# Graph attention front stage: z made on ScalarE, two banks for its turned tiles, slots of 8 chunks, three key banks

## The edit

ScalarE makes z as an Identity activation with scale rstd and bias -mean*rstd; GpSimd now adds EPS, makes the power and the bias, and VectorE only asks for it with its last statistics operation. The two parts of a turned z have a bank each and are turned one behind the other, both at the first chunk of a slot. A slot is 8 chunks long (8 and 9 in turn before), and both projections of a tile stand in its slot (at chunks 3 and 7) where the second stood at the start of the next. The bank for the second part comes from the key ring, which has 3 banks for 4. The steps behind the tiles stand 4 to 7 chunks earlier in the lists.

```diff
--- before.py
+++ after.py
@@ -29,7 +29,7 @@
 BD = 50
 BK = BD * NT
 NBK = N // BD
-KRING = 4
+KRING = 3
 ROUND = 1.5 * 2.0 ** 23
 ST = 128
 NS = (N + NEXP * (ST - 1)) // ST
@@ -240,6 +240,8 @@
         start_i = in_low(2980, P, EC).bitcast(I32)
         startf = in_low(3150, P, EC)
         tile_f = in_low(3320, P, EC)
+        shift_first = in_low(2936, P, NT)
+        low_mean_first = in_low(2948, P, NT)
         wdup = in_low(2590, DH, 4 * DH, "o (n c d) -> o n c d", n=2, c=2)
         attn = in_low(2846, 2 * H, DH)
         attnT = in_low(2910, DH, 2 * H)
@@ -260,10 +262,11 @@
         high = sb(s1, "high", [H, 1])
         least_of = sb(s1, "least_of", [H, 1])
         cd = sb(s1, "cd", [H, H + 1])
-        pzt = ps(s1, "pzt", [128, BANK])
+        pzt_banks = ps(s1, "pzt", [128, 2, BANK])
+        pzt = pzt_banks[:, 0, :]
         pf = ps(s1, "pf", [128, 3, BANK])
         pc = ps(s1, "pc", [128, KRING, BANK])
-        pct = pc[:, KRING - 1, :]
+        pct = pzt_banks[:, 1, :]
         s_w, s_e = sem("w_in"), sem("edges_in")
         s_const, s_ident, s_number = sem("constants"), sem("identity"), sem("numbers")
         s_et, s_ef, s_sd = sem("edge_transposed"), sem("edge_float"), sem("edges_by_lane")
@@ -276,11 +279,12 @@
         s_cd0, s_cb, s_dif = sem("bounds_on_diagonal"), sem("bounds_broadcast"), sem("score_differences")
         s_oh, s_ohf = sem("onehots"), sem("onehots_used")
         s_blk, s_one = sem("count_blocks_copied"), sem("ones_beside_products")
+        s_dev = sem("first_deviation_steps")
 
         n_const = 5
         FIRST = [min(c for c in range(EC) if any(x[0] == b for x in key_pieces(c))) for b in range(NBK)]
         LAST = [max(c for c in range(EC) if any(x[0] == b for x in key_pieces(c))) for b in range(NBK)]
-        SLOT_START = [(17 * k) // 2 for k in range(NT + 2)]
+        SLOT_START = [8 * k for k in range(NT + 2)]
 
         def slot_of(n):
 
@@ -679,12 +683,25 @@
                 nc.gpsimd.memset(FT[:, :, :, DH:DP], 1.0).then_inc(s_const, 1)
                 nc.gpsimd.memset(minus_half[:, :], -0.5).then_inc(s_const, 1)
                 pool.wait_ge(s_const, 3)
+
+                def first_deviation_of(t):
+
+                    answered[0] += 1
+                    pool.wait_ge(s_rq, answered[0])
+                    x, low_x = rstd[:, t:t + 1], low_mean_first[:, t:t + 1]
+                    nc.gpsimd.tensor_scalar(x, mv[:, t:t + 1, 1], EPS, None, ALU.add).then_inc(s_dev, 1)
+                    nc.gpsimd.tensor_scalar(low_x, mv[:, t:t + 1, 0], -1.0, None, ALU.mult).then_inc(s_dev, 1)
+                    pool.wait_ge(s_dev, 3 * t + 2)
+                    nc.gpsimd.tensor_tensor(x, x, minus_half[:, 0:1], ALU.pow).then_inc(s_dev, 1)
+                    pool.wait_ge(s_dev, 3 * t + 3)
+                    nc.gpsimd.tensor_tensor(shift_first[:, t:t + 1], low_x, x, ALU.mult).then_inc(s_ra, 1)
+
                 for t in range(3):
-                    answer_inverse_sqrt(pool, rstd[:, t:t + 1])
+                    first_deviation_of(t)
                 nc.gpsimd.memset(ones[:, :], 1.0).then_inc(s_const, 1)
                 nc.gpsimd.memset(onesr[:, :], 1.0).then_inc(s_const, 1)
                 for t in range(3, NT):
-                    answer_inverse_sqrt(pool, rstd[:, t:t + 1])
+                    first_deviation_of(t)
                 pool.wait_ge(s_out, 1)
                 pool.wait_ge(s_v, 1)
                 nc.gpsimd.memset(X_rows[:, 0, :, 6 * DP:6 * ROOM].bitcast(F32), 1.0).then_inc(s_one, 1)
@@ -778,10 +795,11 @@
                 def turn_z(i, part):
 
                     pe.wait_ge(s_z, i + 1)
-                    pe.wait_ge(s_ztc, 2 * i + part)
+                    if i:
+                        pe.wait_ge(s_ztc, 2 * i - 1 + part)
                     k0, k1 = ((0, 4), (4, 6))[part]
                     for k in range(k0, k1):
-                        ins = nc.tensor.transpose(pzt[:, (k - k0) * P:(k - k0 + 1) * P],
+                        ins = nc.tensor.transpose(pzt_banks[:, part, (k - k0) * P:(k - k0 + 1) * P],
                                                   Z[:, i % 2, k * 128:(k + 1) * 128], ident[0:P, 0:P])
                     ins.then_inc(s_zt, 1)
 
@@ -835,18 +853,17 @@
                         turn_projections()
                     if n == 11:
                         project_attention()
-                    if at == 0 and node_tile(k - 2) is not None:
-                        project(k - 2, 1)
                     if node_tile(k - 1) is not None:
                         if at == 0:
                             turn_z(k - 1, 0)
-                        if at == 2:
                             turn_z(k - 1, 1)
-                        if at == 4:
+                        if at == 3:
                             project(k - 1, 0)
-                    if n == 96:
+                        if at == 7:
+                            project(k - 1, 1)
+                    if n == 93:
                         scores_turned()
-                    if n == 108:
+                    if n == 102:
                         bounds_spread()
                     if n == 150:
                         pe.wait_ge(s_dif, 1)
@@ -1283,7 +1300,15 @@
                     act.wait_ge(s_zt, 2 * i + part + 1)
                     k0, k1 = ((0, 4), (4, 6))[part]
                     nc.scalar.copy(ZT_first[:, i % 2, k0:k1, :],
-                                   pzt[:, 0:(k1 - k0) * P].rearrange("p (k n) -> p k n", n=P)).then_inc(s_ztc, 1)
+                                   pzt_banks[:, part, 0:(k1 - k0) * P].rearrange("p (k n) -> p k n", n=P)).then_inc(s_ztc, 1)
+
+                def z_of(i):
+
+                    act.wait_ge(s_ra, i + 1)
+                    if i >= 2:
+                        act.wait_ge(s_zt, 2 * (i - 1))
+                    nc.scalar.activation(Z[:, i % 2, :], XR[:, i, :], ACT.Identity, bias=shift_first[:, i:i + 1],
+                                         scale=rstd[:, i:i + 1]).then_inc(s_z, 1)
 
                 def take(i, g):
 
@@ -1322,30 +1347,32 @@
                         spread = act.value_load(flag[0:1, 0:1], min_val=0, max_val=1)
                         act.sem_inc(s_ev, 2)
                         act.sem_inc(s_evf, 1)
-                    if at == 0 and node_tile(k - 2) is not None:
-                        take(k - 2, 1)
                     if node_tile(k - 1) is not None:
                         if at == 0:
                             copy_zt(k - 1, 0)
                         if at == 0 and k == 1:
                             take_attention()
-                        if at == 2:
+                        if at == 0:
                             copy_zt(k - 1, 1)
-                        if at == 4:
+                        if at == 3:
                             take(k - 1, 0)
-                    if n == 97:
+                        if at == 7:
+                            take(k - 1, 1)
+                    if at == 7 and node_tile(k) is not None:
+                        z_of(k)
+                    if n == 94:
                         copy_rows()
-                    if n == 118:
+                    if n == 111:
                         small_exps()
                         act.wait_ge(s_ex, 1)
                     for b in range(NBK):
                         if n == LAST[b] + 1:
                             copy_block(b)
-                    if 0 <= n - 119 < NT:
-                        products_of(0, n - 119)
-                    if n == 132:
+                    if 0 <= n - 112 < NT:
+                        products_of(0, n - 112)
+                    if n == 126:
                         products_high(act, 0, 0)
-                    if n == 146:
+                    if n == 140:
                         negated(act, 0, 0)
                 for b in range(NBK):
                     if LAST[b] == EC - 1:
@@ -1530,7 +1557,6 @@
             @block.vector
             def _(dve):
                 ch = steps_done.of(dve)
-                asked_at = {}
                 dve.wait_ge(s_number, 1)
                 ch.mark(nc.vector.tensor_copy(iota[:, :], iota_i))
                 dve.wait_ge(s_number, 2)
@@ -1555,17 +1581,8 @@
                 def scale(i):
 
                     ch.wait()
-                    ch(nc.vector.bn_aggr(mv[:, i, :], stats[:, i, :]))
-                    ch(nc.vector.tensor_scalar(rstd[:, i:i + 1], mv[:, i:i + 1, 1], EPS, None, ALU.add))
-                    asked_at[i] = ask_inverse_sqrt(dve)
-
-                def z_of(i):
-
-                    dve.wait_ge(s_ra, asked_at[i])
-                    if i >= 2:
-                        dve.wait_ge(s_zt, 2 * (i - 1))
-                    nc.vector.tensor_scalar(Z[:, i % 2, :], XR[:, i, :], mv[:, i, 0:1], rstd[:, i:i + 1],
-                                            ALU.subtract, ALU.mult).then_inc(s_z, 1)
+                    asked[0] += 1
+                    nc.vector.bn_aggr(mv[:, i, :], stats[:, i, :]).then_inc(s_rq, 1)
 
                 def onehots(c):
 
```

(12 more changed lines are left out.)

## The computation

```python
x = x + _L0_gnn_ref(_layernorm(x), src, dst, W, attn_l, attn_r, W_res)
x = x + _L0_ffn_ref(_layernorm(x)[None], ...)[0]       # routed experts
x = x + _L1_gnn_ref(_layernorm(x), ...)                 # two graph convolutions
x = x + _L1_ffn_ref(_layernorm(x)[None], ...)[0]

def _layernorm(x, eps=1e-05):
    return (x - mean(x)) / sqrt(var(x) + eps)

def _L0_gnn_ref(h, src, dst, W, attn_l, attn_r, W_res):  # H = 12 heads of 64
    ft = einsum('nhd,od->nho', h.reshape(n, H, 64), W)
    a1, a2 = sum(ft * attn_l, -1), sum(ft * attn_r, -1)
    e = leaky_relu(a1[src] + a2[dst], 0.2)
    w = exp(e - segment_max(e, dst)[dst])
    alpha = w / segment_sum(w, dst)[dst]
    agg = segment_sum(alpha[:, :, None] * ft[src], dst)
    return relu((agg + einsum('nhd,od->nho', h.reshape(n, H, 64), W_res)).reshape(n, 768))
```

## The kernel as it stood

| what | value |
|---|---|
| median of the timed runs | 951.33 us |
| profiled execution: own time, span in the trace | 952.42 us, 950.7 us |
| TensorE busy | 911.7 us (96%) |
| VectorE busy | 552.3 us (58%) |
| ScalarE busy | 298.1 us (31%) |
| GpSimd busy | 64.1 us (7%) |
| last count chunk of the front stage | about 118 us after the span's start |
| TensorE busy, 40 to 60 us, 120 to 140 us | 16.20 us, 20.00 us |
| VectorE busy, 40 to 60 us | 16.35 us |
| ScalarE busy, 40 to 60 us | 9.97 us |
| granted TensorE clock, 40 to 60 us, 80 to 120 us | 1.00, 0.91 |

### Profiler output for the unedited kernel

One profiled execution on the slowest core, in us unless ns is written; L12 is line 12 of the kernel. 1 busy time (PEld: TensorE's weight loads), 2 busy tenths in 40 slices (PEclk: granted clock), 3 DMA queues, 4 the chain that ended last, 5 costly groups with the idle time before them and its releaser, 6 DMA issues.

```text
span 950.7 us, 14992 instructions
## 1 busy us (share of the span) xinstructions
PE 911.7 (96%) x5312; PEld 733.3 (77%) x5312; DVE 552.3 (58%) x1246; ACT 298.1 (31%) x865; POOL 64.1 (7%) x114
## 2 busy tenths in 40 slices
PE   7887899999999999999999999999999999999997
PEld 4564299999999999865666666669995558988885
DVE  7887999999999999952332276522111113333331
ACT  3554546666666664431011122211111110110100
POOL 2000000000000001322222110000000000000000
PEclk9999899999999999999999999999999999999999
DMA  7000111111111110176833473140001006111102
GB/s 172 1 1 20 41 54 42 41 40 40 40 40 40 40 40 14 53 277 185 331 100 133 166 248 128 50 176 1 1 1 50 1 0 186 27 33 33 33 4 63
DMA packets 40167, 69.92 MB, mean 74 GB/s; under 512 B 21103, under 2 KB 25205, under 8 KB 39602
## 3 DMA queue, kind: packets, MB, share of 16 engines
q1 hardware_dynamic: 37423, 58.81, 19.7%
q0 software_dynamic: 2080, 10.23, 3.1%
q10 hardware_dynamic: 611, 0.20, 0.1%
HBM read 50.10 MB, written 19.12 MB: 73 GB/s over the span
## 4 chain that ended last, share of the span: by engine, by line
PE 86%; DVE 8%; ACT 3%; issue 1%; DMA 1%; POOL 1%; DVEq 0%; SPq 0%; POOLq 0%
PE O L941 20%; PE pw L1117 16%; PE pw L1181 7%; PE pa L1146 7%; PE O L938 7%; PE ph L1032 5%; PE py L1056 5%; PE pw L1210 4%; PE pa L1193 4%; PE pf L798 3%; DVE ohk L1575 2%; PE pt L1105 1%; DVE ohw L1574 1%; ACT region L1291 1%; ACT zz L1285 1%
## 5 line engine op out<-in xcount | busy, mean ns | idle before, releaser
L941 PE MATMUL O<-X,masks 125*125 125x260 f32 x1200 | 275.1, 330 | 0.5 <-DVE masks L1752 0.5
L938 PE MATMUL O<-X,CSR 125*125 125x130 f32 (+1 forms) x1080 | 242.8, 225 | 0.0
L941 PEld LDWEIGHTS O<-X,masks 125*125 125x125 f32 x1200 | 219.9, 186 | 0.6 <-issue 0.6
L1752 DVE SCALAR_TENSOR_TENSOR masks<-a2b,NA,CSR 125x375 fp32r<-125x375 f32 (+1 forms) x360 | 211.1, 646 | 4.6 <-PE O L941 4.2
L938 PEld LDWEIGHTS O<-X,CSR 125*125 125x125 f32 x1080 | 203.2, 188 | 0.0
L2019 DVE SCALAR_TENSOR_TENSOR UL<-pw,dinv,UH 125x768 fp32r<-125x768 f32 x20 | 20.3, 1017 | 107.8 <-ACT UH L1495 107.8
L1117 PE MATMUL pw<-W 128*125 128x384 f32 x240 | 79.1, 486 | 0.8 <-ACT W L1488 0.8
L1117 PE MATMUL pw<-region,xr_or_h 128*125 128x384 f32 x240 | 77.6, 486 | 0.0
L1117 PEld LDWEIGHTS pw<-region,xr_or_h 128*125 128x125 f32 x240 | 45.0, 188 | 32.1
L1117 PEld LDWEIGHTS pw<-W 128*125 128x125 f32 x240 | 44.2, 188 | 30.6 <-issue 1.0
L1146 PE MATMUL pa<-CSR,UH 125*128 125x416 f32 (+1 forms) x180 | 63.8, 354 | 0.0
(11 more groups left out here) (239 smaller groups left out, 1272.2 us busy)
## 6 DMA issues: line engine op xcount, KB each, us to landing
a2b<-a_rows SPq DMA_DIRECT2D x12, 610.4 KB
W<-in_L_ffn_W SPq DMA_DIRECT2D x4, 1152.0 KB, 6.5
WM<-in_L_ffn_W SPq DMA_DIRECT2D x4, 1152.0 KB, 10.1
xr_or_h<-in_x SPq DMA_DIRECT2D x10, 336.0 KB
XH<-in_x SPq DMA_DIRECT2D x12, 280.0 KB
z_rows<-region SPq DMA_DIRECT2D x10, 336.0 KB
region<-y_rows SPq DMA_DIRECT2D x10, 336.0 KB
x_rows<-xr_or_h SPq DMA_DIRECT2D x10, 336.0 KB
```

Of the source, the lines that this page charges most:

```text
L938: nc.tensor.matmul(O[0:P, bank, d - d0, 2 * DP:plain_end], CSR[:, s, d * P:(d + 1) * P], X_rows[:, buf, s, 4 * DP:2 * DP + plain_end], sta ...
L941: ins = nc.tensor.matmul(O[0:P, bank, d - d0, 0:4 * DP], kept, X[:, buf, s, 0:4, :].rearrange("p k d -> p (k d)"), start=s == 0, stop=s == ...
L1752: nc.vector.scalar_tensor_tensor(masks[:, s, 0:(d1 - d0) * P], a2b[:, buf, d0 * P:d1 * P], NA1[:, s, bass.ds(h, 1)], CSR[:, s, d0 * P:d1 * ...
```

## A guess before measuring

The prediction took a TensorE-ScalarE loop through one set of projection banks to bound the first 118 us. It summed 951.3 + 8.6 (loop) + 0.5 (first tile) + 2.8 (tail) = 963 us, range 955 to 968.

## On the chip

The edit cost 1.6% of the run time.

The changed kernel takes 967.53 us at the median, against 952.99 us for the kernel before on the same chip: a ratio of 1.0155, 95% interval 1.0136 to 1.0173, so about 15 us slower. Medians are over all executions of a kernel, and the ratios leave out the slow ones, such as one of 4806.94 us of the kernel before. The profiled execution took 967.72 us, with a span of 966.0 us; the span of before was 950.7 us.

What follows compares the result with a forecast made beforehand.

Steps and rivals of the forecast that it cites:

- What bounds the stage: First 118 us: a TensorE-ScalarE loop through the single set of projection banks sets the pace, 6.77 us a tile, not VectorE.
- The main cause: ScalarE's list: z (about 0.9 us) behind the second half's copies, then four turns (about 0.65 us), both enter the loop.
- The loop: One tile's cycle between TensorE and ScalarE: 7.7 us, 0.95 more than before; over nine repeats +8.6 us.
- The gain of two banks: In each tile's loop both halves turn at once and two z copies run back to back, about 1.0 us for 1.62.
- The first tile: Start of the front stage: perhaps 0.5 us more for GpSimd's longer chain and z.
- The tail: VectorE's list after the extremes at 85.33 us: seven more chunks at 0.40 us remain, +2.8 us.
- Three key banks: Key ring: should not bind, since a block's successor comes about eight chunks after its last use; no time added.
- The rival: Front stage: ScalarE's z slips under a projection, VectorE's list sets the pace, about 938 to 942 us; no separate chance given.

## Looking back

### Why the prediction was right, and which terms were off

The prediction was 963 us, in a range of 955 to 968 us, for a kernel before of 951.3 us. Measured: 967.53 us, 1.0155 times the kernel before (1.0136 to 1.0173), near the upper end of the range. The direction and the mechanism held; three terms of the sum were too small or missing. Where 12 us more were forecast, the spans of the two traces differ by 15.3: 1.0 us more for the loop, 1.1 more for the first tile and 2.6 for the clock, 0.3 less for the tail and 1.0 less behind the front stage.

- **What bounds the stage: right.** The prediction said that the front stage is paced by a loop between TensorE and ScalarE through one set of projection banks, 6.77 us a tile, and not by VectorE. Relieving VectorE of z and a small operation gave nothing: its wait for TensorE to free the one-hot ring grew from 11.3 to 38.3 us, and with z moved to ScalarE in the kernel before and nothing else changed it grew to 23.2 us at the same loop of 6.77 us.
- **The main cause: right, and shown.** ScalarE runs its list in order. The change put z of the next tile right behind the copies of the second projected half, and TensorE's next step, the turn, needs that z. So z and the turn lie in the loop one behind the other, where before z was ready a tile ahead. With z alone moved in ScalarE's list to between the two halves' copies, and all else of the change kept, the kernel took 952.31 us, 1.0003 times the kernel before, and the loop was 6.08 us for 7.83 (seven of the nine; the other two were about 6.57). With z on ScalarE alone added to the kernel before, where that list has it ahead of the second half's copies, the loop stayed at 6.77 us and the kernel was 1.0017 times its time. The added 1.06 us of ScalarE a tile is thus not what costs the time; its place is. That z had to wait its turn shows in the trace: ScalarE stood idle for 1.19 us before the second half's copies at 48.55 us and then began z at 49.40 us, though GpSimd had z's bias ready at 42.48 us. The Trainium skill, "TensorE: Matmul & The Clock Gate", section "Architectural detail: the array is 16× 32×32, not 1× 128×128", states that the queues of ScalarE and VectorE are strict first in, first out. The trace agrees: in these 1.19 us z did not pass the copies ahead of it.
- **The loop: right in form, 0.13 us short.** The prediction added up a new loop of 7.7 us; measured 7.83. z until the turns is 1.11 us where 0.9 was estimated from another activation's 1.31 us for 1300 elements (z, with 768 elements and a scale and a bias for each row, took 1.06 us); turn 0.69 for 0.65; copies 0.89 for 1.0. Over nine loops +9.6 us for +8.6 (the prediction took 0.95 us more a tile, where 7.7 - 6.77 is 0.93).
- **The gain of two banks: right, and hidden.** The prediction gave the two z copies back to back 1.0 us for 1.62. With z back on VectorE and the rest of the change kept, the copies took 0.89 us in a row, the loop was 6.08 us for 6.77 (two of nine were 6.57), and the kernel took 950.97 us, 0.9979 times before (0.9956 to 1.0002), so a gain in the trace is not clear in the time.
- **The first tile: mis-sized.** Forecast +0.5 us, measured +1.64 us at the copy of the first tile's second half. GpSimd had the scale at 13.19 us and the bias at 13.63 us, but ScalarE, whose list has the copies of the weights ahead, began z at 14.20 us and took 1.03 us for it, where VectorE had z done by 13.33 us. The turn began at 15.28 us instead of 13.38. The prediction priced GpSimd's longer chain and not ScalarE's queue: with z back on VectorE and GpSimd's chain kept, that copy came only 0.38 us later than before.
- **The tail: right.** Seven more chunks behind the extremes of the scores were forecast at +2.8 us (the other steps behind the tiles moved by three to seven chunks); from the last tile's second half to the first mask the traces show +2.5 us.
- **The clock: missing.** The prediction had no term for it. In the profiled execution the granted clock fell to 0.79 and 0.81 in two stretches of 8 us in which the kernel before had 1.00, and two loops were 2.6 us longer in all. TensorE had been busy for 5.62 of the 8 us ahead of the first dip, about as in the other stretches at 1.00 (5.62 to 5.66), so why it fell just there stays open. With six matmuls without use ahead of the turns of each tile from the second on, which kept TensorE busy for 1.52 us of its new wait, the dips were gone from the trace and the first mask came 2.2 us earlier, but the median was 967.48 us, with executions from 966.04 to 973.53 us. So the 2.6 us are shown for one execution only; that all four had the same mean clock of 0.989 makes them likely for the others.
- **Three key banks: right.** They did not bind; no wait of TensorE for a copied block appears in the trace.

The rival, that z slips under a projection, VectorE sets the pace and the kernel takes 938 to 942 us, had too large a prize: when z was put there the loop fell only to 6.08 us, VectorE still waited 19.8 us for the one-hot ring, and the kernel was level with before.

### What to carry to other kernels

When a step moves to another engine, its place in that engine's list matters more than its length: write the loop down as a cycle through both lists, and see whether the step is ready a round ahead or becomes a link. Here 1.06 us of ScalarE were free under a projection; one group of copies further down the list they and the turns behind them lay in the loop, and the kernel took 15 us more. An engine that is busy most of the time but waits for another one in the same stage (VectorE in the kernel before, 31.72 of 40 us) need not be the limit; relieving it here only lengthened its wait.

### What the runs showed of the hardware that was not expected

The two kernels with a loop of 6.08 us, the changed one with z earlier in ScalarE's list and the changed one with z back on VectorE, started the attention heads with a low clock in their profiled executions, although TensorE was busy in the whole stretch. Between 120 and 140 us (busy time and instructions of PE, PEld, DVE, ACT, POOL, granted clock, DMA share, GB/s), with z earlier on ScalarE:

```profile
120.00:140.00 20.00, 20.00 (x95) 20.00 (x95) 12.46 (x21) 5.79 (x20) 0.00 (x0) 0.50 0.15 33
```

With z on VectorE:

```profile
120.00:140.00 20.00, 20.00 (x119) 20.00 (x119) 13.45 (x24) 4.61 (x15) 0.00 (x0) 0.65 0.15 33
```

The kernel before had 1.00 there and 176 matmuls. A clock of 0.50 is the lower of the two levels, 1.2 GHz, for all 20 us; in the first of the two kernels it went on into the next 20 us (mean 0.79, 141 matmuls), in the second these had 1.00. In the 20 us before, TensorE was busy about 16 us with many short gaps in these two and in the kernel before (granted 0.86, 0.84 and 0.91). With z on ScalarE in the kernel before and nothing else changed, the clock was 0.66 in the 8 us ahead of the heads (112 to 120 us) and yet 1.00 from 120 to 128 us, so a low clock ahead of the heads does not by itself carry over.

These executions took 967.35 and 958.70 us against medians of 952.31 and 950.97 us. From 120 to 160 us they got through 117 and 57 matmuls fewer than the kernel before, which at its 176 in 20 us is an estimated 13 and 6.5 us. So most of such a difference can come from the clock at one change of stage.

The Trainium skill, "TensorE: Matmul & The Clock Gate", section "What's actually happening", says that the clock is set by how busy the engine has been recently, that it has a half and a full rate, and that activity releases the throttle. The two rates agree with the rows above (0.50 for a whole stretch, a projection of 2.90 us for 1.58). That activity releases it does not show in the stretch of 0.50, in which TensorE was busy for 20.00 of 20 us, and here the measurement decides. No run here shows why the lower level lasted so long.
